# The Q projection from whole fp32 weights: weights stationary, the transposed h streamed

### Which function is being tuned?

```python
h = jnp.maximum(_layernorm(x, axis=-1), 0.0)            # 96 x 1024
# first layer, called with x = h
q = x @ wq.T + bq                                        # 1024 x 1024 weights each
k = x @ wk.T + bk
v = x @ wv.T + bv
q2 = (q @ wiq.T + biq).reshape(N, H, D).transpose(1, 0, 2)
k2 = (k @ wik.T + bik).reshape(N, H, D).transpose(1, 0, 2)
v2 = (v @ wiv.T + biv).reshape(N, H, D).transpose(1, 0, 2)
scores = jnp.einsum('hnd,hmd->hnm', q2, k2) * scale + mask[None]
attn = jax.nn.softmax(scores, axis=-1)
out = jnp.einsum('hnm,hmd->hnd', attn, v2)               # then wo, bo
# layers two to four: SAGE (four 1024 x 1024 products), GCN (one), GCN with 1024 x 256 and 256 x 1024
```

### Which lines change?

Q's weights are no longer split. `first_product` holds a 128 x 128 fp32 block of `raw` in TensorE and streams a 128 x 96 fp32 block of the transposed h (`wide`), 64 matmuls in all, so that Q comes out transposed. VectorE adds its bias, laid out per partition (`bq`), as it moves Q into `wide`; Q's transposes, its bias matmuls and its copy into `ev` are gone, and `wide` is then split for Q2. The first layer's h is normalised by VectorE directly, transposed with the identity, and rectified on the way out of the banks, one half by ScalarE and one by VectorE. Units 0 and 1 are loaded in halves; the small transfers (biases, edges, bias of Q, rows of edges, edge weights) are queued behind units 0 to 2 rather than behind unit 0. The cast of the rows goes from GpSimd to ScalarE, the low part of the biases from GpSimd to VectorE, the edges' arithmetic comes last in GpSimd's set-up, and both one-hot tiles are made ahead of K's low parts. The warming matmuls are 13 and 13 where they were 10, 3 and 1.

```diff
 CHUNKS = 2 * UNITS
-BY_DVE = 1
+HALVED = 2
+WHOLE = 2 * FIRST_UNIT[K]
...
-EVENTS = [("h0T", 2), ("eqA", 2), ("eqB", 2), ("qT", 2), ("voids", 1), ("kT", 2), ("keyA", 2), ("keyB", 1),
+EVENTS = [("h0T", 2), ("eqA", 2), ("eqB", 2), ("voids", 1), ("kT", 2), ("keyA", 2), ("keyB", 1),
...
-WARM = {"h0T": 10, "eqA": 3}
+for _j in range(2):
+    FILL["qT", _j] = FILL[Q, _j]
+WARM = 13
...
-def gnn_kernel(nc, x_in, weights, biases, edges, edge_rows, edge_w, out):
+FROM_SBUF = {("h0T", 0): 1, ("h0T", 1): 2, ("qT", 0): 3, ("qT", 1): 4}
+def gnn_kernel(nc, x_in, weights, biases, edges, bias_q, edge_rows, edge_w, out):
...
         rows_i = late[0:2, 12 * N + EC * N:12 * N + EC * N + EPAD].bitcast(i32)
-        rows_b = qk[0:2].rearrange("p a c n -> p (a c n)")[:, 0:EPAD // 2].bitcast(bf16)
+        rows_b = h[0:2, 0:EPAD // 2].bitcast(bf16)
+        wide = qk[:, 1]
...
         bcol = sb("bcol", [N, 12])
+        bq = sb("bq", [P, KC])
...
         raw_used = [sem(f"raw_used{r}") for r in range(RAW)]
+        first_loaded = [sem(f"first_loaded{u}") for u in range(HALVED)]
         hi_ready = sem("hi_ready")
-        first_hi = sem("first_hi")
...
         drained = [sem(f"drained{b}") for b in range(8)]
+        bq_loaded = sem("bq_loaded")
+        wide_lo = sem("wide_lo")
...
         warm_ready, sel_f_ready, sel_ready, ident_ready = sem("warm_ready"), sem("sel_f_ready"), sem("sel_ready"), sem("ident_ready")
+        packing_ready = sem("packing_ready")
...
-            load(0, 0)
-            sp.dma_start(edges_i[:, :, :], edges).then_inc(edges_loaded, 16)
+            for u in range(HALVED):
+                for c, loaded in enumerate((first_loaded[u], raw_loaded[u])):
+                    sp.dma_start(raw[:, u, c, :], weights[u, :, c * D:(c + 1) * D]).then_inc(loaded, 16)
+            load(HALVED, HALVED)
...
                 sp.dma_start(b_raw[p:p + 12, :], biases).then_inc(biases_loaded, 16)
+            sp.dma_start(edges_i[:, :, :], edges).then_inc(edges_loaded, 16)
+            sp.dma_start(bq[:, :], bias_q).then_inc(bq_loaded, 16)
...
             sp.dma_start(ew[:, :], edge_w.to_broadcast([N, 4])).then_inc(ew_loaded, 16)
-            for r in range(1, RAW):
+            for r in range(HALVED + 1, RAW):
...
             step(g.tensor_copy(key[:, :], key_i[:, :]))
-            pool.wait_ge(edges_loaded, 16)
-            step(g.tensor_copy(edges_f[:, :, :], edges_i[:, :, :]))
-            step(g.tensor_scalar(src_pair[:, :], src, float(PAIR), 0.0, ALU.mult, ALU.add))
-            step(g.tensor_tensor(pair[:, :], src_pair[:, :], dst, ALU.add))
-            g.tensor_tensor(key[:, :], key[:, :], typ, ALU.add).then_inc(edges_ready, 1)
-            pool.wait_ge(edges_ready, 1)
...
                                  base=0, pattern=[[0, P]], channel_multiplier=1))
-            step(g.tensor_copy(packing_b[:, :], packing[:, :]))
-            pool.wait_ge(rows_loaded, 16)
-            g.tensor_copy(rows_b, rows_i).then_inc(rows_ready, 1)
-            pool.wait_ge(rows_ready, 1)
-            pool.wait_ge(bias_hi, 1)
-            g.tensor_tensor(b_parts[32:44, :], b_raw[32:44, :], b_parts[32:44, :].bitcast(f32), ALU.subtract)\
-                .then_inc(bias_lo, 1)
-            pool.wait_ge(bias_lo, 1)
+            g.tensor_copy(packing_b[:, :], packing[:, :]).then_inc(packing_ready, 1)
...
             g.tensor_scalar(no_edge[:, :], ones[0:N, 0:N], NO_EDGE, 0.0, ALU.mult, ALU.add).then_inc(no_edge_ready, 1)
+            pool.wait_ge(edges_loaded, 16)
+            step(g.tensor_copy(edges_f[:, :, :], edges_i[:, :, :]))
+            step(g.tensor_scalar(src_pair[:, :], src, float(PAIR), 0.0, ALU.mult, ALU.add))
+            step(g.tensor_tensor(pair[:, :], src_pair[:, :], dst, ALU.add))
+            g.tensor_tensor(key[:, :], key[:, :], typ, ALU.add).then_inc(edges_ready, 1)
...
             a = nc.scalar
-            steps, done = [0], [BY_DVE]
+            steps, done = [0], [WHOLE]
...
                     u, c = divmod(s, 2)
-                    if c == 0 or s == BY_DVE:
+                    if c == 0:
                         act.wait_ge(raw_loaded[u % RAW], 16 * (u // RAW + 1))
-                    if s >= RING:
-                        act.wait_ge(ring_free, s - RING + 1)
+                    if s >= WHOLE + RING:
+                        act.wait_ge(ring_free, s - WHOLE - RING + 1)
...
+            def wide_hi(name, slot):
+                for j in range(2):
+                    b, n = FILL[name, j]
+                    act.wait_ge(drained[b], n)
+                    a.activation(a_hi[:, slot, tcols(j), :], wide[:, tcols(j), :], ACT.Copy).then_inc(act_hi, 1)
...
             norm(0)
+            b = wait_full(("h0T", 0))
+            a.activation(wide[:, tcols(0), :], tview(b), ACT.Relu).then_inc(drained[b], 1)
+            wide_hi("h0T", 0)
...
             a.activation(sel[:, :, :], sel_f, ACT.Copy).then_inc(sel_ready, 1)
-            acts_hi("h0T", 0, (0,))
-            weights_hi(2)
-            acts_hi("h0T", 0, (1,))
...
             a.activation(b_parts[:, :], b_raw, ACT.Copy).then_inc(bias_hi, 1)
-            weights_hi(BEFORE[K] + 2)
-            copy_out(Q)
-            weights_hi(BEFORE[V] + 1)
-            acts_hi("qT", 1)
+            act.wait_ge(rows_loaded, 16)
+            a.activation(rows_b, rows_i, ACT.Copy).then_inc(rows_ready, 1)
+            weights_hi(BEFORE[V])
+            wide_hi("qT", 1)
...
             for j in range(2):
-                act.wait_ge(scaled, 2)
+                act.wait_ge(scaled, 1)
...
             v = nc.vector
-            steps, done = [0], [0]
+            steps, done = [0], [WHOLE]
...
                     done[0] += 1
-                    if s < BY_DVE:
-                        dve.wait_ge(first_hi, s + 1)
-                    else:
-                        dve.wait_ge(hi_ready, s - BY_DVE + 1)
+                    dve.wait_ge(hi_ready, s - WHOLE + 1)
...
+            def wide_low(name, slot):
+                for j in range(2):
+                    dve.wait_ge(act_hi, HI_COUNT[name, j])
+                    v.tensor_tensor(a_lo[:, slot, tcols(j), :], wide[:, tcols(j), :],
+                                    a_hi[:, slot, tcols(j), :].bitcast(f32), ALU.subtract).then_inc(wide_lo, 1)
...
                 step(v.bn_stats(stats[:, j, :], x[:, hcols(j)]))
-            dve.wait_ge(ident_ready, 1)
-            norm(0, ident)
-            dve.wait_ge(raw_loaded[0], 16)
-            for s in range(BY_DVE):
-                v.tensor_copy(w_hi[:, s, :], raw[:, 0, s, :]).then_inc(first_hi, 1)
-            weights_lo(1)
-            acts_lo("h0T", 0, (0,))
-            weights_lo(2)
-            acts_lo("h0T", 0, (1,))
-            weights_lo(BEFORE[K] + 4)
+            v.bn_aggr(mv[:, :], stats[:, :, :].rearrange("p a b -> p (a b)")).then_inc(var_ready, 1)
+            dve.wait_ge(std_ready, 1)
+            step(v.reciprocal(std[:, 1:2], std[:, 0:1]))
+            for j in range(2):
+                v.tensor_scalar(h[:, hcols(j)], x[:, hcols(j)], mv[:, 0:1], std[:, 1:2], ALU.subtract, ALU.mult)\
+                    .then_inc(centered, 1)
+            b = wait_full(("h0T", 1))
+            v.tensor_scalar(wide[:, tcols(1), :], tview(b), 0.0, None, ALU.max).then_inc(drained[b], 1)
+            wide_low("h0T", 0)
+            dve.wait_ge(bias_hi, 1)
+            v.tensor_tensor(b_parts[32:44, :], b_raw[32:44, :], b_parts[32:44, :].bitcast(f32), ALU.subtract)\
+                .then_inc(bias_lo, 1)
...
             dve.wait_ge(edges_ready, 1)
+            one_hot(oh_dst, dst)
+            one_hot(oh_src, src)
+            weights_lo(BEFORE[K] + 6)
+            dve.wait_ge(bq_loaded, 16)
+            dve.wait_ge(wide_lo, 2)
+            for j in range(2):
+                b = wait_full((Q, j))
+                v.tensor_tensor(wide[:, tcols(j), :], tview(b), bq[:, tcols(j)].unsqueeze(2).to_broadcast([P, HC, N]),
+                                ALU.add).then_inc(drained[b], 1)
+            weights_lo(BEFORE[K] + 7)
...
             mark_same("eqA", 1)
-            weights_lo(BEFORE[K] + 6)
+            weights_lo(BEFORE[K] + 8)
+            wide_low("qT", 1)
...
             mark_same("eqB", 3)
-            weights_lo(BEFORE[V] + 1)
-            acts_lo("qT", 1)
...
             v.tensor_tensor(live[:, :], live[:, :], key[:, :], ALU.mult).then_inc(live_ready, 1)
-            weights_lo(BEFORE[V] + 5)
-            one_hot(oh_dst, dst)
-            weights_lo(BEFORE[V] + 6)
-            one_hot(oh_src, src)
...
             t = nc.tensor
-            owed = [False]
+            owed = [None]
...
                                    stop=False)
-                    if owed[0]:
-                        ins.then_inc(ring_free, 1)
-                        owed[0] = False
+                    if owed[0] is not None:
+                        ins.then_inc(owed[0], 1)
+                        owed[0] = None
...
-            def keep_warm(name, count=None):
+            def keep_warm(name):
```

(57 more changed lines are left out.)

### What does the profiler show before the change?

One profiled execution on the slowest core, in us unless ns is written; L12 is line 12 of the kernel. 1 busy time (PEld: TensorE's weight loads), 2 busy tenths in 40 slices (PEclk: granted clock), 3 DMA queues, 4 the chain that ended last, 5 costly groups with the idle time before them and its releaser, 6 DMA issues.

```text
span 203.9 us, 2685 instructions
## 1 busy us (share of the span) xinstructions
PE 186.2 (91%) x939; PEld 127.9 (63%) x939; DVE 169.5 (83%) x215; ACT 135.6 (67%) x195; POOL 22.5 (11%) x34
## 2 busy tenths in 40 slices
PE   7568999999799979899599999899999999999983
PEld 3444665666577757677367658566676666666672
DVE  5389949989999999958968988999879994996741
ACT  2478449299689893748978919977259952593331
POOL 7289900000000000000410000000000000000000
PEclk9967999999999999999889999999999999999999
DMA  5999997987789857791753965399985999600002
GB/s 133 274 392 423 373 410 275 325 299 301 235 328 337 339 206 286 283 427 47 291 190 129 349 268 196 122 407 378 418 341 180 421 362 434 252 0 0 0 0 77
DMA packets 7991, 53.55 MB, mean 263 GB/s; under 512 B 1158, under 2 KB 1158, under 8 KB 1580
## 3 DMA queue, kind: packets, MB, share of 16 engines
q1 hardware_dynamic: 7980, 53.40, 69.6%
HBM read 53.00 MB, written 0.39 MB: 262 GB/s over the span
## 4 chain that ended last, share of the span: by engine, by line
PE 58%; DVE 27%; ACT 5%; DMA 4%; issue 2%; SPq 2%; POOL 0%; ACTq 0%
PE bank L739 45%; DVE w_lo L441 15%; DMA raw<-in_weights 4%; PE bank L801 4%; ACT w_hi L306 3%; DVE a_lo L458 2%; PE bank L703 2%; PE bank L995 1%; PE bank L978 1%; PE bank L790 1%; PE bank L717 1%; DVE nmax L619 1%; PE bank L935 1%; PE bank L924 1%; DVE late L616 1%
## 5 line engine op out<-in xcount | busy, mean ns | idle before, releaser
L441 DVE TENSOR_TENSOR w_lo<-raw,w_hi 128x1024 fp32r<-128x1024 f32 x100 | 120.8, 1263 | 5.1 <-ACT w_hi L306 4.8
L306 ACT ACTIVATE w_hi<-raw 128x1024 fp32r<-128x1024 f32 x99 | 97.3, 1051 | 9.7 <-DMA raw<-in_weights 9.7
L739 PE MATMUL bank<-w_hi,a_hi 128*96 128x512 f32 x192 | 66.7, 413 | 8.9 <-DVE w_lo L441 8.9
L739 PE MATMUL bank<-w_lo,a_hi 128*96 128x512 f32 x192 | 64.3, 400 | 0.0
L739 PE MATMUL bank<-w_hi,a_lo 128*96 128x512 f32 x192 | 62.4, 400 | 0.0
L739 PEld LDWEIGHTS bank<-w_hi,a_hi 128*96 128x96 f32 x192 | 30.4, 167 | 22.8 <-DVE w_lo L441 8.3
L739 PEld LDWEIGHTS bank<-w_hi,a_lo 128*96 128x96 f32 x192 | 31.7, 165 | 13.9 <-issue 0.2
L739 PEld LDWEIGHTS bank<-w_lo,a_hi 128*96 128x96 f32 x192 | 31.8, 166 | 13.6 <-issue 0.5
L325 ACT ACTIVATE a_hi<-bank 128x384 fp32r<-128x384 f32 (+1 forms) x23 | 10.6, 481 | 14.8 <-PE bank L790 6.8
L318 ACT ACTIVATE ev<-bank 96x512 f32<-96x512 f32 (+1 forms) x13 | 7.4, 577 | 13.2 <-PE bank L739 11.6
L458 DVE TENSOR_TENSOR a_lo<-bank,a_hi 128x384 fp32r<-128x384 f32 (+1 forms) x23 | 12.0, 543 | 5.0 <-ACT a_hi L325 5.0
(11 more groups left out here) (145 smaller groups left out, 128.3 us busy)
## 6 DMA issues: line engine op xcount, KB each, us to landing
raw<-in_weights SPq DMA_DIRECT2D x50, 1024.0 KB, 5.4
x<-in_x SPq DMA_DIRECT2D x2, 192.0 KB, 2.6
out_x<-x SPq DMA_DIRECT2D x2, 192.0 KB, 2.1
ev<-in_biases SPq DMA_DIRECT2D x3, 48.0 KB
edges_i<-in_edges SPq DMA_DIRECT2D x1, 19.5 KB, 8.2
late<-in_edge_rows SPq DMA_DIRECT2D x1, 13.0 KB
ew<-in_edge_w SPq DMA_DIRECT2D x1, 1.5 KB, 6.9
```

The lines of the kernel that those rows point to most:

```text
L306: a.activation(w_hi[:, s % RING, :], raw[:, u % RAW, c, :], ACT.Copy).then_inc(hi_ready, 1)
L441: v.tensor_tensor(w_lo[:, s % RING, :], raw[:, u % RAW, c, :], w_hi[:, s % RING, :].bitcast(f32), ALU.subtract).then_inc(raw_used[u % RAW], 1)
L739: return t.matmul(psum[banks[j]][0:N, :], lhs[:, slot, k, :], rhs[:, (g0 + k) % RING, hcols(j)], start=start, stop=stop)
```

### What were the times without the change?

| what | value |
|---|---|
| time, median of 3 | 204.63 us (204.62 to 204.94) |
| the profiled execution's own time | 205.68 us |
| span of its profile | 203.9 us |
| TensorE matmul busy | 186.2 us (91%), 939 instructions |
| VectorE busy | 169.5 us (83%), 215 instructions |
| ScalarE busy | 135.6 us (67%), 195 instructions |
| GpSimd busy | 22.5 us (11%), 34 instructions |
| DMA | 53.55 MB, mean 263 GB/s |
| chain that ended last | PE 58%, DVE 27%, ACT 5%, DMA 4% |

### What was expected?

The prediction took coupled weight transfers, their split and TensorE's products to bound 14 to 83 us, then TensorE; K's start 6.5 us earlier gave 204.6 - 6.5 = 198.1, stated as 198.0 us, range 194.5 to 201.5.

### Did it help?

Faster: a run takes 2.9% less time than it did.

The kernel after takes 198.70 us (median of 4, 198.11 to 198.83) where the kernel before took 204.62 us (204.23 to 204.94) beside it: a ratio of 0.9706, 95% interval 0.968 to 0.9732, or 6 us less. The profiled execution took 198.79 us with a span of 197.0 us. The forecast was 198.0 us, 194.5 to 201.5. A time is the median of all executions and a ratio is taken over the fast ones alone, so the two differ a little, most of all in the first four experiments, beside which the kernel before ran twice in a slower state (207.15 and 207.31 us).

What follows compares the result with a forecast made beforehand.

Steps and rivals of the forecast that it cites:

- the one-hots: VectorE: the edges' one-hots move ahead of K's split, where VectorE did two instructions in 5.20 us; no separate gain given.
- The time and the direction: Whole kernel: 198.0 us, range 194.5 to 201.5; chance of faster 0.93, same 0.02, slower 0.05.
- K's start: TensorE: K starts near 22 us instead of 28.54, with unit 4 issued earlier and landing near 19.
- nothing changes behind about 83 us: From 83.19 us on, TensorE sets nearly everything and the change touches nothing of it.
- Q's length on TensorE: Q's product: 48 split matmuls (11.1 us) become 64 fp32 ones, an estimated 7.0 us from the aggregation's 16 in 1.76.
- The lead at K: K's start comes 6.5 us earlier; VectorE's queue holds V up somewhat, but most of the lead should survive.
- The ten microseconds off VectorE: Q's eight low parts, 10.1 us, leave VectorE by 83 us, so most of the lead should survive.
- The stall by late small transfers: Ahead of K's split, late small transfers stall VectorE; one condition of the 206 us case; slower has chance 0.05.
- The slower time, 206 us: Q's unsplit weight loads do not hide, products cost twice 0.11 us or more, VectorE stalls: 206 us; slower, chance 0.05.

Runs made afterwards that it cites:

- the first four experiments: Kernel before: casts moved, 202.22 us; one-hots early too, 200.41. Kernel after: one-hots late, 201.10; half of Q's matmuls left out, 198.31.

### Why the prediction held in its time, and which of its steps missed

The kernel became 6 us faster (ratio 0.9706, 0.968 to 0.9732) for two reasons. TensorE reaches V 4.1 us earlier (42.73 to 38.67), because Q no longer waits for low parts and leaves no transposes behind; and the two one-hot tiles, 2.8 us of VectorE together, moved out of VectorE's full stretch into time in which it was idle. In the changed kernel the one-hots put back between V's low parts, with nothing else touched, gave 201.1 us instead of 198.7. The start of K2's last twelve matmuls on TensorE, called the late mark below, came at 79.11 instead of 76.39, against 83.19 before. So the 6.8 us at that mark are 4.1 for the early start and 2.7 for the one-hots.

**The time and the direction: held.** The prediction took a lead of 6.5 us, all of it made at K's start, to 198.1 us and stated 198.0; the time is 198.7. That the sum came out so near is in part luck: the lead at K's start was 3.4 us, and two terms that the sum did not have, Q's transposes (0.7 us) and the one-hots (2.7), made up the rest of the 6.8 at the late mark. The prediction also held that nothing changes behind about 83 us: 120.7 us before and 120.6 after.

**Q's length on TensorE: missed, by a factor of two.** The prediction put the 64 fp32 matmuls at 7.0 us, from a row of the aggregation (a product of h with a 96 x 96 matrix, in fp32) with 16 matmuls in 1.76 us. The program issues eight matmuls per aggregation, and the trace has sixteen: each fp32 matmul is two instructions there. The 64 of Q are 128 in the chain, at 0.111 us each, 14.26 us in all, longer than the 11.1 us of the split form. The Trainium skill, "FP8 and Floating Point Precision", section "TensorE Precision Notes", states that true fp32 takes four passes through the array. The trace agrees that fp32 is dear: 0.223 us for 96 columns, against 0.231 us for 512 in the split form. It shows two instructions for the four passes; how the passes fall on them, and whether they or the weight loads (busy for 14.4 us too) set the 0.111 us, no run shows.

**K's start: missed by 3.1 us.** It was put near 22 us, where it had been at 28.54, because the units of weights would be issued earlier and unit 4, K's first, would land near 19; K started at 25.14. The premise was wrong for this unit: the small transfers still stand ahead of units 3 and 4, and unit 4 was issued at 9.41 us where it had been at 6.79. ScalarE could take it only at 22.38, 1.2 us later than before (21.18). Landings vary by as much between kernels that transfer alike, but the two orders stay apart: 19.66 to 21.18 in the three kernels with the old order of transfers, 21.25 to 22.38 in the five with the new one. Nor did the queue move more in the first 20 us (295 GB/s against 302). Q ended on TensorE at 24.83, so arrival with its split and TensorE ended almost together. With half of Q's matmuls left out (7 us less on TensorE at full clock) K started only 1.2 us earlier, when its first low part was there. So the misjudged length of Q could put off K's start by about that and no more. The time of that run was the same, 198.3 us, but its granted clock had fallen to 0.50 in the waits for units and K's first twelve matmuls took 4.61 us instead of 2.77; what a shorter Q at full clock would bring it does not show.

**The lead at K: 3.4 us instead of 6.5, and made up behind it.** The prediction had the lead made at K's start and partly lost by V. It was the other way: 3.4 us at K, 4.1 at V (Q's eight transposes, 0.66 us in the chain of before, are among them), 6.8 at the late mark. The one-hots were named as work moved into time with room for it, but got no term of their own. They are worth 2.7 us: from V's bias to the late mark it is 40.5 us in every kernel that makes them late and 37.7 in every one that makes them early.

**The ten microseconds off VectorE: right as an amount, wrong as a reason for the lead to last.** VectorE did 10.9 us less up to the late mark, and the idle time grew by 4.1. Filling its wait for the biases in the changed kernel with eight subtractions of the low parts' size (10.12 us) gave 198.55 us, no change. The low parts of Q stood where the kernel waits for transfers anyway; taking them out is worth something only through what waited for them.

**What waited for them: TensorE, because of GpSimd.** In the kernel before, a cast and a subtraction of GpSimd (14.56 to 16.12, 16.21 to 19.45 us) stretched two low parts of Q to 5.74 us together, where eight took 9.52 without them. With these two instructions moved to ScalarE and VectorE and Q still split the time was 202.2 us, 2.4 less, and with the one-hots early as well 200.4, 4.2 less. In the changed kernel the two put back on GpSimd cost nothing (198.6 us). So of whole Q weights' gain, 2.4 us could also be had by moving two small instructions, and 1.7 us by the medians (1.9 by the marks) only by the rest of the change. By the timelines this rest is K's start (26.39 to 25.14 us) and the transposes, 0.66 us. K starts earlier because Q does: Q's first matmul stands at 10.40 us instead of 11.98, where it waited for the first low part of VectorE, and from there to K it is 14.7 us whole and 14.4 split. The two rows, changed kernel first (start us, us, what, idle before):

```profile
10.40 14.43 PE L817 MATMUL bank<-qk,raw 128*128 128x96 f32 x128
```

```profile
11.98 0.67 PE L736 MATMUL bank<-w_hi,a_hi 128*96 128x512 f32 x2 [2.96 <-DVE w_lo L435]
```

No run took this rest apart further, and whole weights are not shown to be all of it: the normalising of h, the order of the transfers and the longer warming changed as well. The granted clock was 1.00 from 8 to 20 us in the changed kernel; it was 0.77 (8 to 14) and 0.66 (14 to 20) before, and 0.95 and 0.77 with Q split, the casts moved and the one-hots early. There eight matmuls of Q took 3.60 us, where at the 0.231 us of the later ones they take 1.85. An estimate from that trace: at full clock the third chunk could have started at 16.5, when its low part was done (15.29 + 1.22), instead of 17.30, so more warming ahead of a split Q might win up to 0.8 us of the 1.9. That was not tried.

The intervals of these runs reach about 0.6%, or 1.2 us, to either side. The marks in the traces, 2.3 and 4.9 us for the two moves, stand within 0.7 us of the medians; by the ratios the moves are worth 1.7 and 3.8 us.

**The stall by late small transfers, named as the way to a slower time: it came, and cost nothing.** VectorE waited 9.0 us for the biases, but ahead of K's split, which could not have started, as ScalarE had no chunk of K before 22.38. The slower time, 206 us, also had fp32 matmuls of Q at twice 0.11 us or more for a condition. These came too (0.223 us), and did not bring it.

### What carries over to other kernels?

Count what a row counts: read a matmul's instructions against the program's loops before scaling a row, since an fp32 matmul of the program is two here (an fp32 transpose is one). Time removed from a busy engine is worth what waits for it at that place, so look for when the data arrive before summing busy time; here ten microseconds of VectorE were free where the next weights had not arrived, and 2.8 us moved out of a full stretch came back nearly whole. When a change comes with moves of small work, try the moves alone: here they gave two thirds of the gain. And a transfer issued in the same queue behind others is only as early as what stands ahead of it: read its issue in the trace, not the intention.

### What did the hardware show that had not been expected?

A two-input instruction of VectorE beside one of GpSimd that reads SBUF stood still until that one had ended, and the profile shows it as busy meanwhile. The two low parts in the kernel before:

```profile
14.80 2.41 DVE L441 TENSOR_TENSOR w_lo<-raw,w_hi 128x1024 fp32r<-128x1024 f32 x1 [0.93 <-ACT w_hi L306]
17.13 3.41 DVE L441 TENSOR_TENSOR w_lo<-raw,w_hi 128x1024 fp32r<-128x1024 f32 x1
```

The first ended at 17.21, which is the end of GpSimd's cast (16.12) and 1.1 us, and the next near 20.55, which is the end of GpSimd's subtraction (19.45) and 1.1 us; alone it takes 1.2 us. It goes the other way too. With VectorE busy throughout, in the changed kernel with eight subtractions added, GpSimd's cast of the edges took 1.29 us instead of 0.22. The Trainium skill, "SBUF — State Buffer", section "SBUF: two separate sides", states that the two share a pair of ports under "an exclusive lock, not a bandwidth split", which the one that starts first holds for its whole instruction; these numbers agree.
